# A state-space block inside a four-layer kernel: the decay matrix by a scan over spread exponentials, the tokens' high half written by ScalarE, and new instruction orders

**Profile.** The page is one execution under the profiler, slowest core; times in us unless marked ns, Lnnn a source line. Parts: engine busy times, 40 slices in busy tenths (PEclk is TensorE's granted clock), DMA queues, the critical chain, the costliest instruction groups (busy, mean ns, idle before and its releaser), DMA issues.

```text
span 148.3 us, 2656 instructions; the slowest of 8 cores (145.5 to 148.3 us)
## 1 busy us (share of the span) xinstructions
PE 121.4 (82%) x904; PEld 90.1 (61%) x904; DVE 119.5 (81%) x276; ACT 98.1 (66%) x188; POOL 57.5 (39%) x84
## 2 busy tenths in 40 slices
PE   6499409995995659999999999997989987999810
PEld 4378307784784447665663766576968765878600
DVE  0359897877988986689799799999799985579793
ACT  3372638299867942989999976997926661776300
POOL 7000020015526240003999994660183611356521
PEclk9959985799999999999999999999999996999985
DMA  3999999961000000000000296000000000000103
GB/s 97 222 323 312 281 336 202 314 208 57 0 4 2 0 4 4 0 0 0 4 2 2 76 273 256 0 0 0 0 7 0 0 0 4 0 0 2 35 9 106
DMA packets 3984, 11.66 MB, mean 79 GB/s; under 512 B 512, under 2 KB 2048, under 8 KB 3584
## 3 DMA queue, kind: packets, MB, share of 16 engines
q1 hardware_dynamic: 3968, 11.44, 25.4%
HBM read 10.92 MB, written 0.52 MB: 77 GB/s over the span
## 4 chain that ended last, share of the span: by engine, by line
PE 38%; DVE 29%; ACT 15%; issue 11%; DMA 3%; POOL 1%; POOLq 0%; SPq 0%; DVEq 0%; ACTq 0%
PE bank L428 30%; DVE up_lo L907 3%; DVE h L1003 3%; DMA early<-in_xt 3%; DVE ffn_w L893 2%; DVE st L1138 2%; ACT sg L755 2%; ACT stage_a L727 2%; PE bank L477 2%; DVE early L893 1%; PE bank L579 1%; DVE yy L1153 1%; ACT hh L771 1%; PE bank L596 1%; DVE bank L1158 1%
## 5 line engine op out<-in xcount | busy, mean ns | idle before, releaser
L1250 POOL TENSOR_TENSOR hl<-h,hh 128x256 f16<-128x256 f32 x20 | 14.3, 720 | 27.5 <-ACT hh L771 27.4
L1003 DVE SCALAR_TENSOR_TENSOR h<-bank,cols,sg 128x256 f32<-128x256 f32 (+1 forms) x24 | 11.3, 482 | 5.6 <-ACT sg L755 2.9
L755 ACT ACTIVATE sg<-bank,cols 128x256 f32<-128x256 f32 x20 | 9.2, 473 | 8.7 <-PE bank L428 8.4
L428 PE MATMUL bank<-th,ffn_w 128*128 128x256 f16 x60 | 13.0, 290 | 0.2 <-DVE tl L893 0.2
L428 PE MATMUL bank<-th,up_hi 128*128 128x256 f16 x44 | 11.4, 299 | 1.6 <-DVE tl L893 1.6
L428 PE MATMUL bank<-early,attn_w_hi 128*128 128x256 f16 x48 | 10.8, 330 | 2.0 <-DVE early L893 2.0
L428 PE MATMUL bank<-fc_hi,ffn_w 128*128 128x256 f16 x64 | 10.8, 272 | 0.8 <-issue 0.8
L1284 POOL TENSOR_SCALAR_AFFINE_SELECT decay<-decay 128x512 f32<-128x512 f32 x8 | 6.0, 772 | 14.1 <-ACT decay L841 14.1
L428 PE MATMUL bank<-tl,up_hi 128*128 128x256 f16 x44 | 11.4, 299 | 0.0
L428 PE MATMUL bank<-tl,ffn_w 128*128 128x256 f16 x44 | 11.2, 285 | 0.0
L833 ACT ACTIVATE Rh<-upto,ah 128x128 f16<-128x128 f16 x32 | 9.8, 402 | 0.0
(11 more groups left out here) (218 smaller groups left out, 408.0 us busy)
## 6 DMA issues: line engine op xcount, KB each, us to landing
stage_c<-in_dn SPq DMA_DIRECT2D x2, 768.0 KB, 11.9
stage_a<-in_up SPq DMA_DIRECT2D x1, 1408.0 KB, 8.6
stage_b<-in_fc SPq DMA_DIRECT2D x1, 1024.0 KB, 16.0
stage_a<-in_fc SPq DMA_DIRECT2D x1, 1024.0 KB, 7.1
stage_a<-in_up0b SPq DMA_DIRECT2D x1, 896.0 KB, 10.6
decay<-in_wssm SPq DMA_DIRECT2D x1, 776.0 KB, 15.5
early<-in_xt SPq DMA_DIRECT2D x2, 256.0 KB, 5.0
stage_a<-in_up0a SPq DMA_DIRECT2D x1, 512.0 KB, 6.8
```

Source lines behind the costliest of these rows:

```text
L428: op = mm(dst, left, right, start=first and n == 0, stop=last and n == len(pairs) - 1, skip_group_check=True)
L755: nc.scalar.activation(sg[:, q % 2, :], src[:, 0:HT], ACT.Silu, scale=scale[:, 2 * p:2 * p + 1]).then_inc(f["sg"], 1)
L1003: v.scalar_tensor_tensor(out=h32[p0:P, q % 2, :], in0=src[p0:P, c0:c0 + HT], scalar=scale[p0:P, t:t + 1], in1=sg[p0:P, q % 2, :], op0=ALU. ...
L1250: g.tensor_tensor(hl[:, p, tokens(h)], h32[:, q % 2, :], hh[:, p, tokens(h)], ALU.subtract).then_inc(f["hl"], 1)
```

**Timings so far.**

- time, median of 3: 150.39 us (149.99 to 160.12)
- the profiled execution: 150.13 us, span 148.3 us on the slowest core (145.5 to 148.3)
- busy, share of the span: PE 121.4 us (82%), weight loads 90.1 (61%), DVE 119.5 (81%), ACT 98.1 (66%), POOL 57.5 (39%)
- the chain of waits by engine: PE 38%, DVE 29%, ACT 15%, issue 11%, DMA 3%, POOL 1%

**Task.**

```python
hs = _layernorm(hidden, ln_w, ln_b)
z, xb, Bp, Cp, dt = split(hs @ W_in)          # xh, Bh: xb, Bp repeated over 4 heads each
dt = softplus(dt + dt_bias);  dA = exp(dt * -exp(A_log))          # 8 heads
state = state * dA_t + (dt_t * x_t) B_t;  y_t = state . C_t       # for every token
y = (y + D * xh) * silu(z)
out = rmsnorm(y) @ W_out + gelu(hs @ fc1_w + fc1_b) @ fc2_w + fc2_b + hidden
```

**Modification.** E is no longer an exponential of sums but a running product. ACT takes the exponential of the steps themselves (`step`), PE spreads each head's column over the partitions by a transpose of a broadcast column, and DVE scans along the row: state = state * factor + entry, where `entries` is 1 on the diagonal and 0 elsewhere and the factor of each head's first column is pushed down to 0 by `heads_off` (-200 in the exponent on partition 0), so that heads don't run into each other. Rh, Rl, the exponents' matmuls and the masks go. ACT writes the tokens' high half `hsh` straight from PSUM, ahead of `hs32`. All four lists are reordered; among other things DVE's low halves of fc1 and wout come earlier, and PE's second `restsum` comes ahead of `wout 1`.

```diff
 # PE
-            def seg(c):
+            def spread(c):
+                pe.wait_ge(step_done, c // TPH + 1)
                 for g in range(NG):
-                    mm(dst[:], after16[:], Rh[:, c % 2, group, :], start=True, stop=False)
-                    ready(mm(dst[:], after16[:], Rl[:, c % 2, group, :], start=False, stop=True), name)
+                    for j in range(GH):
+                        of_head = step[:, c, g * GH + j:g * GH + j + 1].to_broadcast([P, P])
+                        last = nc.tensor.transpose(dst[:, j * P:(j + 1) * P], of_head, ident[:])
+                    ready(last, name)
 # ACT
-                for m in range(KD):
-                    last = nc.scalar.activation(hs32[:, m, tokens(h)], ...)
-                last.then_inc(hs_done, 1)
+                for to, done in ((hsh, hsh_done), (hs32, hs_done)):
+                    for m in range(KD):
+                        last = nc.scalar.activation(to[:, m, tokens(h)], ...)
+                    last.then_inc(done, 1)
+            def steps_out(h):
+                nc.scalar.activation(step[:, c, :], aexp[:, c, :], ACT.Exp, bias=heads_off[:]).then_inc(step_done, 1)
-            def exponents(c):
-                    for h in range(g * GH, (g + 1) * GH):
-                        last = nc.scalar.activation(Rh[:, c % 2, h, :], upto16[:], ACT.Copy, scale=ah32[:, c, h:h + 1])
-            def seg(c):
-                    nc.scalar.activation(E[...], src[:], ACT.Exp).then_inc(E_done, 1)
 # DVE
-                v.tensor_copy(hsh[:, :, tokens(h)], hs32[:, :, tokens(h)]).then_inc(hsh_done, 1)
-                v.tensor_copy(ah[:, c, :], aexp[:, c, :]).then_inc(ah_done, 1)
-                v.tensor_copy(ah32[:, c, :], ah[:, c, :]).then_inc(ah_done, 1)
-                low(al[:, c, :], aexp[:, c, :], ah[:, c, :]).then_inc(al_done, 1)
-            def exponents(c):
-                    v.tensor_tensor(Rl[:, c % 2, group, :], al[:, c, group]..., upto16[:]..., ALU.mult)
+            def spread(c):
+                    v.tensor_tensor_scan(E[:, c, g * GH:(g + 1) * GH, :].rearrange("p h t -> p (h t)"), src[:],
+                                         entries[:], 0.0, ALU.mult, ALU.add).then_inc(E_done, 1)
 # POOL
-            def masked(c):
-                    g.affine_select(out=e, in_=e, pattern=[[0, GH], [1, P]], compare_op=ALU.is_ge, fill=0.0, ...)
```

More of the change, by code:

```diff
@@ L50 @@
 DECAY_FLOOR = -110.0
+HEADS_OFF = -200.0
 SSM_DENOM = float(D) ** 0.5 / S
@@ L101 @@
     "pe": [
[9 rows of a table removed]
[L111 to L114, removed]
[13 rows of a table added]
     ],
     "act": [
[9 rows of a table removed]
-        ("z", 3), ("exph", 3), ("seg", 2), ("decays", 1), ("seg", 3), ("silu", 0), ("silu", 1), ("silu", 2),
[7 rows of a table removed]
[9 rows of a table added]
@@ L134 @@
+        ("silu", 0), ("silu", 1), ("bc", 1, 2), ("z", 3), ("silu", 2), ("hi", "dn1"), ("turned", 0), ("silu", 3),
[6 rows of a table added]
     ],
     "dve": [
[1 row of a table removed]
[1 row of a table added]
         ("vh", 0), ("lo", "up0a", 0), ("lo", "up0a", 1), ("res", 0), ("stats", "attn", 0), ("lo", "up0b", 0),
[5 rows of a table removed]
-        ("hs", 0), ("up0", 1, 5), ("hsl", 0), ("sum0", 1), ("stats", "ffn0", 1), ("small", 0), ("hat", 1), ("dtr", 0),
[3 rows of a table removed]
-        ("lo", "fc1", 3), ("stl", 0), ("state", 1), ("pairs", 2), ("fc1", 0), ("fc1", 1), ("pairs", 3), ("stl", 1),
[3 rows of a table removed]
-        ("lo", "up1", 4), ("fc2", 0), ("turned", 3), ("sumy", 0), ("stats", "ssm", 0), ("fc2", 1), ("ynorm", 0),
@@ L152 @@
-        ("exact", 1), ("sumy", 1), ("tq", 0), ("stats", "ssm", 1), ("up1", 0, 0), ("ynorm", 1), ("up1", 0, 1),
[3 rows of a table removed]
-        ("last", 1), ("last", 2), ("last", 3),
[8 rows of a table added]
+        ("dtr", 1), ("dt", 1), ("pairs", 0), ("pairs", 1), ("stl", 0), ("bc", 1, 1), ("state", 1), ("spread", 2),
[4 rows of a table added]
+        ("y", 3), ("fc2", 0), ("turned", 2), ("sumy", 0), ("stats", "ssm", 0), ("turned", 3), ("fc2", 1),
+        ("ynorm", 0), ("exact", 1), ("sumy", 1), ("tq", 0), ("stats", "ssm", 1), ("up1", 0, 0), ("ynorm", 1),
[3 rows of a table added]
+        ("stats", "ffn1", 3), ("last", 2), ("last", 3),
@@ L157 @@
     ],
     "pool": [
[L159 to L163, removed]
@@ L164 @@
-        ("sumy", 1), ("uph1", 0, 1), ("uph1", 0, 2), ("uph1", 0, 3), ("uph1", 0, 4), ("uph1", 0, 5), ("uph1", 1, 1),
-        ("uph1", 1, 2), ("uph1", 1, 3), ("sum1", 0), ("uph1", 1, 4), ("uph1", 1, 5), ("sum1", 1), ("sum1", 2),
-        ("sum1", 3),
[3 rows of a table added]
+        ("twice", 1), ("gate", 0), ("xw", 2), ("gate", 1), ("dx", 2), ("xdt", 3), ("rms", 0), ("dx", 3), ("gate", 2),
[3 rows of a table added]
     ],
@@ L176 @@
     "bc": lambda h, j: [f"bc{h}_{j}"], "decays": lambda h: [f"cum{h}"],
-    "seg": lambda c: [f"seg{c}_{g}" for g in range(NG)], "pairs": lambda c: [f"pairs{c}_{g}" for g in range(NG)],
+    "spread": lambda c: [f"spread{c}_{g}" for g in range(NG)], "pairs": lambda c: [f"pairs{c}_{g}" for g in range(NG)],
     "yi": lambda c: [f"yi{c}"], "yx": lambda c: [f"yx{c}"], "ds": lambda c: [f"ds{c}"],
@@ L239, in build @@
         upto, after = sb("upto", [P, P]), sb("after", [P, P])
-        upto16, after16 = (sb(n, [P, P], F16) for n in ("upto16", "after16"))
+        entries, heads_off = sb("entries", [P, GH * P]), sb("heads_off", [P, 1])
         spare = sb("spare", [P, 1])
@@ L286, in build @@
         dt, aexp = sb("dt", [P, NT, NH]), sb("aexp", [P, NT, NH])
-        ah32 = sb("ah32", [P, NT, NH])
-        ah, al = sb("ah", [P, NT, NH], F16), sb("al", [P, NT, NH], F16)
+        step = sb("step", [P, NT, NH])
         decs = sb("decs", [P, NHALF, 3, TPH, NH])
-        Rh, Rl = sb("Rh", [P, 2, NH, P], F16), sb("Rl", [P, 2, NH, P], F16)
         st = sb("st", [P, NG, GH, HD])
@@ L310, in build @@
         ffn = {n: {s: sem(f"{s}_{n}") for s in ("sg", "h", "hh", "hl", "mixh", "mixl")} for n in "01"}
-        (xh_done, xl_done, k_done, kv_done, cum_done, vh_done, vhh_done, xa_done, th_done, tl_done,
-         vx_done, hsc_done, twice_done, shift_done, hat_done, x2_done, x2b_done, hs_done, hsh_done, hsl_done, xbn_done, dtz_done, absz_done, e_done,
-         u_done, l_done, dt_step, dt_done, a_done, ah_done, al_done, bch_done, bc_done, decs_done, Rh_done, Rl_done, E_done, Em_done,
-         W_done, xdt_done, dx_done, xw_done, yi_done, yb_done, y_done, st_step, st_done, sth_done, stl_done, z_done, silu_done, yg_done, ss_done,
-         rms_step, rms_done, ygh_done, ygl_done, gl_done, glh_done, gll_done, m_done, ya_done, qh_done, ql_done,
-         yout_done) = (sem(n) for n in (
-             "xh_done xl_done k_done kv_done cum_done vh_done vhh_done xa_done th_done tl_done "
-             "vx_done hsc_done twice_done shift_done hat_done x2_done x2b_done hs_done hsh_done hsl_done xbn_done dtz_done absz_done e_done "
-             "u_done l_done dt_step dt_done a_done ah_done al_done bch_done bc_done decs_done Rh_done Rl_done E_done Em_done "
-             "W_done xdt_done dx_done xw_done yi_done yb_done y_done st_step st_done sth_done stl_done z_done silu_done yg_done ss_done "
-             "rms_step rms_done ygh_done ygl_done gl_done glh_done gll_done m_done ya_done qh_done ql_done "
-             "yout_done").split())
@@ new lines, in build @@
+        (xh_done, xl_done, k_done, kv_done, cum_done, vh_done, vhh_done, xa_done, th_done, tl_done, vx_done,
+         hsc_done, twice_done, shift_done, hat_done, x2_done, x2b_done, hs_done, hsh_done, hsl_done, xbn_done,
+         dtz_done, absz_done, e_done, u_done, l_done, dt_step, dt_done, a_done, bch_done, bc_done, decs_done,
+         E_done, W_done, xdt_done, dx_done, xw_done, yi_done, yb_done, y_done, st_step, st_done, sth_done,
+         stl_done, z_done, silu_done, yg_done, ss_done, rms_step, rms_done, ygh_done, ygl_done, gl_done, glh_done,
+         gll_done, m_done, ya_done, qh_done, ql_done, yout_done, step_done) = (sem(n) for n in (
+            "xh_done xl_done k_done kv_done cum_done vh_done vhh_done xa_done th_done tl_done vx_done hsc_done "
+            "twice_done shift_done hat_done x2_done x2b_done hs_done hsh_done hsl_done xbn_done dtz_done "
+            "absz_done e_done u_done l_done dt_step dt_done a_done bch_done bc_done decs_done E_done W_done "
+            "xdt_done dx_done xw_done yi_done yb_done y_done st_step st_done sth_done stl_done z_done silu_done "
+            "yg_done ss_done rms_step rms_done ygh_done ygl_done gl_done glh_done gll_done m_done ya_done qh_done "
+            "ql_done yout_done step_done").split())
@@ L340, in build @@
             for g in range(NG):
-                release[f"seg{c}_{g}"] = (E_done, c * NG + g + 1)
+                release[f"spread{c}_{g}"] = (E_done, c * NG + g + 1)
                 release[f"pairs{c}_{g}"] = (W_done, c * NG + g + 1)
@@ L567, in decays @@
                 ready(last, f"cum{h}")
-            def seg(c):
+            def spread(c):
```

(109 more changed lines are left out.)

**Forecast.** The prediction took PE and DVE as the limits from 65 to 121 us. DVE's 4 us more, less 3 hidden in idle time and 1.5 won back, left about half a microsecond gained: 149.8 us, range 146.3 to 153.5.

**Effect.** Run time went up by 2.8%.

The changed kernel takes 154.84 us (154.35 to 156.86) against 150.39: the ratio is 1.0275, interval 1.0226 to 1.0324, slower. Some executions run several per cent longer with the cores of one die at a lower clock; times here are medians of all executions, ratios and intervals leave those out. The profiled execution was the slowest of the five, 156.86 us, with a span of 155.1 us on its slowest core, core 1, and 150.8 to 152.9 on the other seven.

A forecast was written before the change was run, and what follows sets the result against it.

The forecast's parts named there:

- The net is +4 - 3 - 1.5.: Whole kernel: 4 us more DVE work, 3 hidden in DVE's idle time, 1.5 back from earlier work; about half a microsecond gained.
- DVE ends some 4 us heavier.: DVE: eight scans (10.8 us) replace eight low-half products (5.1 us), 5.7 us more; casts and small splits give back about 1.5.
- About 3 of these can hide where DVE idles.: DVE in 52:65, busy 9.88 of 13 us: low halves of fc1 and wout drawn ahead hide about 3 of 4 us.
- One hop leaves the path of the tokens, the decay matrix is ready some us earlier, and the exactness sum ... is drawn ahead: 1 to 2 us back.: Tokens' path, decay matrix and the exactness sum at 116 to 121 us: all come earlier, giving back 1 to 2 us.
- PE stays level, within 1.5 us.: PE: 16 exponent matmuls, about 6 us, exchanged for 32 transposes, about 5 us; busy time level within 1.5 us.
- The way that I named for slower, 154.5 us: Scans fall where DVE is already saturated and nothing is taken away, so the whole 4 us stay; chance of slower 0.23.

**Why the prediction was wrong.**

**The main cause.** The kernel has a branch that skips the low products of the first feed-forward layer, and it ends at the start of the Mamba2 block. The new order of TensorE's list put the 12 products of the block's small columns (`small 0`) ahead of that end instead of behind it. At that end TensorE stands still for some 3 us, in time with a transfer on the instruction queue; before, 13 products filled most of that, 1.07 us of wait was left, and the granted clock stayed at 1.00. In the changed kernel nothing filled it: 3.29 us of wait right behind another of 1.18, and the clock fell to between 0.50 and 0.72 in 58 to 64 us on every core, that is, part of the time to 1.2 GHz. With those products put back behind the branch's end, and what ACT and DVE do with their results moved accordingly, the kernel took 150.94 us instead of 154.84, against 150.35 for the kernel before. With the branch's end moved to the end of the block, in TensorE's list alone and in both kernels, they took 152.25 (changed) and 152.71 us (before). Both kinds of run give the same answer: with the place of that end taken out, the change gains and loses next to nothing.

**"The net is +4 - 3 - 1.5."** This is the step that failed. I added up the work that the change brings to each engine and lets go, and read the new orders only for what they draw ahead into idle time. That the same orders change what stands behind a jump was not in the sum, although the trace of before shows the wait (1.07 us, "issue", at 54 us) and the diff shows the step moving. The sum had this at nothing. Its price was 2.6 us where only that end was moved, and at most 3.9 us where the 12 products went back behind it, an edit that also took away most of the wait of 1.18 us.

**"DVE ends some 4 us heavier."** True of the mechanism and not of the change. With the new way to the decay matrix in the old orders DVE has 123.1 us of work on one core for 119.2 before, and the kernel takes 159 us (157.2 to 162.6). In the new orders it has 118.9: eight scans are 9.3 us of busy time, not 10.8 (1.21 us each, 1.35 forecast), and other instructions got shorter. The product of the state with its decays takes 414 ns instead of 706, the last layer's low halves 681 instead of 870 and, in the largest piece, 950 instead of 2018. In the old orders they are 876, 871 and 2014, so the orders did this; which neighbour had slowed them was not tested.

**"About 3 of these can hide where DVE idles."** They did not hide there: DVE is busy for 9.64 us of 52 to 65 us where it was 9.88. The low halves went in front of the feed-forward layer's last products, whose last low half came 4.2 us later on one core (54.38 us against 50.22). Yet moving three of them back gave no gain (155.59 us); the wait behind the branch, 3.04 to 3.58 us, stayed.

**"One hop leaves the path of the tokens, the decay matrix is ready some us earlier, and the exactness sum ... is drawn ahead: 1 to 2 us back."** The low half of the first half's tokens starts 1.4 us earlier (49.23 us against 50.67 on one core). The second half's comes 9.5 us later (70.13 against 60.63), behind the first scans. That lateness hardly reached the end: with the second half put first the kernel took 155.99 us. The gain at the end is there on some cores: from the turn of the tokens for the last layer to the end of the kernel all cores take 25.7 to 25.8 us, before 25.5 on some and 27.3 on others, where the clock fell (0.81 in 121 to 130 us on four cores). Whether the earlier sum did that was not tested.

**"PE stays level, within 1.5 us."** Held: 32 transposes are 4.0 us of busy time, 5 forecast, for 6.1 of products.

**The way that I named for slower, 154.5 us,** gave nearly the measured time for a reason that the runs do not bear out: it wanted DVE 4 us heavier in the changed kernel, and DVE is not.

**What stays open.** The same 12 products put ahead of the branch's end in the kernel before cost 1.0 us only (151.38), with 1.96 to 2.42 us of wait and a lower clock on three of eight cores. The traces show a reason for the shorter wait: there the 12 products stand right ahead of the branch's end with nothing to wait for between, and the transfer of code starts 0.5 to 0.7 us before the last of them ends. In the changed kernel it starts 0.4 to 0.7 us after the last product, which had itself waited for VectorE. That this is the whole difference was not tried. Open too is why nothing is gained, although ACT has 10.6 and POOL 8.6 us less to do: with the 12 products behind the branch's end the changed kernel is still 0.3% above the kernel before, and from the first turn of the block's tokens to the turn for the last layer its cores take 75.7 to 77.0 us against 73.5 to 74.1, 1.3 us of which is work that the kernel before does ahead of that stretch.

**What to carry to other kernels.**

A step list that is reordered around a runtime branch must be read at the branch's end first: count which instructions stand right behind it, and right ahead of it with nothing to wait for between, look for an "issue" wait there, and keep ready work in that place. When TensorE waits several microseconds, price the slower clock behind the wait too (products of 256 columns took 0.42 us for 0.27). And test a new mechanism in the old order and the new order by itself: here the mechanism in the old orders took 157.2 to 162.6 us and the whole change 154.84, so the new orders won back a part of what it cost, which the one timing of the whole change hides.

**What the runs showed of the hardware.**

- At a branch's end TensorE goes on 2.3 to 3.1 us after a transfer of some 16 KB (164 GB/s for 0.1 us) starts on the instruction queue: so on every core where the wait shows, in both kernels and all eight experiments. What is at hand runs meanwhile, 13 products in the kernel before and none in the changed one, so the idle time itself is 1.02 to 1.57 us in the one and 3.05 to 3.59 in the other.
- A branch's end moved to another place takes its price along: put ahead of the turn of the tokens for the last layer it cost the kernel before 2.2 us, with a wait of 2.88 to 3.33 us there and a clock of 0.62 to 0.66 in 121 to 130 us.
- The same wait can cost more or less by the clock behind it: in the run with three low halves moved back one core waited 3.13 us, kept a clock of 1.00 and took 76.0 us from the first turn of the block's tokens to the turn for the last layer; the other seven waited 3.04 to 3.58 us, fell to 0.50 to 0.79 in 58 to 64 us and took 77.6 to 79.9.
- A VectorE scan costs 1.21 us over 512 float elements and 0.71 over 256, where a product of two tensors over 512 takes 0.68 to 0.69.
